# High part of the second half's exponentials: from a cast on VectorE to an activation on ScalarE

### Which function is being tuned?

```python
scores = jnp.einsum('bhqd,bhkd->bhqk', q, k) * scale
scores = jnp.where(causal[None, None], scores, -jnp.inf)
att = jax.nn.softmax(scores, axis=-1)
y = jnp.einsum('bhqk,bhkd->bhqd', att, v)
```

### What was edited?

ScalarE computes the high part of both halves from the score bank. The cast on VectorE is gone; the second half's extra exponential stands on ScalarE ahead of the one that writes `pT`.

```diff
-            def high_p(b):
-
-                ve.wait_ge(exp_done[1], at(b, 1))
-                ve.wait_ge(pv_done[1], b)
-                cp(ph[:, 0, H // 2:, :], pT[:, H // 2:, :]).then_inc(p_hi[1], 1)
-
...
                 row_max(b, 0)
-                if has_tail:
-                    high_p(o)
                 if has_front:
                     low_xT(n)
                 row_max(b, 1)
...
             stats(NB - 2, s_stats2)
-            high_p(NB - 1)
             low_p(ve, NB - 1, 1)
...
-            def exp_high(b):
-                sc.wait_ge(T_ready[0], at(b, 1))
-                sc.wait_ge(pv_done[0], b)
-                sc.activation(flat(ph[:, 0, 0:H // 2, :]), ring[0][:, :], ACT.Exp,
-                              bias=lift[:, :]).then_inc(p_hi[0], 1)
+            def exp_high(b, half):
+                sc.wait_ge(T_ready[half], at(b, 1))
+                sc.wait_ge(pv_done[half], b)
+                sc.activation(flat(ph[:, 0, 8 * half:8 * half + 8, :]), ring[half][:, :], ACT.Exp,
+                              bias=lift[:, :]).then_inc(p_hi[half], 1)
...
-                exp_high(b)
+                exp_high(b, 0)
                 exp(b, 0)
                 if has_tail:
                     save_ynT(o)
                 if has_front:
                     save_kT(n, 1 - p)
+                exp_high(b, 1)
                 exp(b, 1)
```

### Where does the old version spend its time?

How to read it: one execution, slowest core, us unless ns; L and a number is a source line. 1 busy time by engine, 2 the same in 40 slices (tenths; PEclk the granted TensorE clock), 3 DMA queues, 4 the chain that set the end, 5 groups by cost and what they waited for, 6 DMA issues and landing times. The chain is left out here.

```text
span 502.3 us, 10752 instructions
## 1 busy us (share of the span) xinstructions
PE 400.4 (80%) x3946; PEld 281.6 (56%) x3946; DVE 366.2 (73%) x815; ACT 242.4 (48%) x395; POOL 211.9 (42%) x161
## 2 busy tenths in 40 slices
PE   1295789999999999976733312999999999999993
PEld 1163467666677766754532211485766767585762
DVE  0094688999889889987779983476868777685741
ACT  1082266655556665542240000658494846749450
POOL 3006034434433343341494005165848466572613
PEclk9997799999999999998655555899999999999997
DMA  4575000000000000000004042027465472826303
GB/s 137 169 225 168 2 2 12 12 21 11 10 10 10 10 10 10 22 12 12 11 0 152 22 168 60 27 55 200 98 172 155 116 198 65 209 59 194 43 2 42
DMA packets 27966, 36.61 MB, mean 73 GB/s; under 512 B 3443, under 2 KB 24564, under 8 KB 27764
## 3 DMA queue, kind: packets, MB, share of 16 engines
q1 hardware_dynamic: 21794, 27.71, 17.2%
q0 software_dynamic: 6144, 8.52, 9.4%
HBM read 27.77 MB, written 8.45 MB: 72 GB/s over the span
## 5 line engine op out<-in xcount | busy, mean ns | idle before, releaser
L349 POOL TENSOR_TENSOR ph<-pT,ph 128x1024 f16<-128x1024 f32 x31 | 65.9, 2126 | 119.9 <-ACT pT L1149 89.4
L651 PE MATMUL ring<-kT,wh 128*128 128x512 f16 x384 | 87.8, 388 | 1.4 <-DVE kT L1055 1.4
L1279 POOL DMA_INDIRECT out<-parts,token_of x32 | 68.4, 2137 | 34.5 <-DVE parts L1071 30.2
L1272 POOL DMA_INDIRECT got<-token_rows,token_of x32 | 40.2, 1257 | 83.7 <-issue 39.4
L1060 DVE TENSOR_TENSOR xwin<-pT,xwin 128x512 f16<-128x512 f32 x64 | 44.2, 691 | 39.3 <-ACT pT L1242 39.2
L1237 ACT ACTIVATE xwin<-ring,b1e 128x512 f16<-128x512 f32 x64 | 44.0, 687 | 57.5 <-PE ring L651 56.1
L651 PEld LDWEIGHTS ring<-kT,wh 128*128 128x128 f16 x384 | 37.6, 99 | 46.0 <-issue 3.5
L1242 ACT ACTIVATE pT<-ring,b1e 128x512 f32<-128x512 f32 x64 | 43.5, 680 | 0.0
L670 PE MATMUL ring<-wh,xwin 128*128 128x256 f16 x384 | 43.2, 273 | 0.0
L782 DVE TENSOR_REDUCE negmax<-ring 128x8 f32<-128x1024 f32 x32 | 39.1, 1221 | 1.6 <-PE ring L488 1.6
L670 PEld LDWEIGHTS ring<-wh,xwin 128*128 128x128 f16 x384 | 37.5, 98 | 4.4
(11 more groups left out here) (205 smaller groups left out, 945.5 us busy)
## 6 DMA issues: line engine op xcount, KB each, us to landing
stage<-in_w SPq DMA_DIRECT2D x16, 1024.0 KB, 6.6
stage<-in_wdT SPq DMA_DIRECT2D x3, 1024.0 KB, 21.8
token_rows<-rows SPq DMA_DIRECT2D x1, 2112.0 KB, 8.0
out<-resid SPq DMA_DIRECT2D x16, 128.0 KB, 1.7
b<-in_b SPq DMA_DIRECT2D x1, 1024.0 KB, 5.7
xwin<-in_xwin SPq DMA_DIRECT2D x1, 736.0 KB
got<-token_rows,token_of POOLq DMA_INDIRECT x32, 3.2
out<-parts,token_of POOLq DMA_INDIRECT x32, 5.1
```

Of the source, the lines that this page charges most:

```text
L349: e.tensor_tensor(ph[:, 1, h, :], pT[:, h, :], ph[:, 0, h, :], ALU.subtract).then_inc(p_lo[half], 1)
L651: x = mm(o, W1[p][i][:, k, f * P:(f + 1) * P], gT[j][:, k, :], start=n == 0, stop=n == len(split_terms) - 1)
L1272: gp.indirect_dma_start(got[p][:, t, :], None, table, bass.IndirectOffsetOnAxis(ap=token_of[:, e, t:t + 1], axis=0)).then_inc(got_in, 16)
L1279: gp.indirect_dma_start(out_rows, bass.IndirectOffsetOnAxis(ap=token_of[:, e, t:t + 1], axis=0), contrib[:, t, :], None, compute_op=ALU.ad ...
```

### How fast was the old version?

| what | value |
|---|---|
| time, median of 3 (lowest to highest) | 503.27 us (502.29 to 503.95) |
| the profiled execution: its own time, its span | 504.48 us, 502.3 us |
| TensorE matmuls busy | 400.4 us, 80% |
| VectorE busy | 366.2 us, 73% |
| ScalarE busy | 242.4 us, 48% |
| GpSimd busy | 211.9 us, 42% |
| casts of `high_p`, 16 | 664 to 685 ns each, from 68.3 to 235.5 us |
| exponentials from a bank of 128x1024, float32 out, 32 | 1104 ns each |

### What was expected?

The prediction took a loop through engines, closed by the second score bank's release, to bound each step: 14 x 0.43 = 6.0 us plus about 0.4 us for the last step, 503.3 + 6.4 = 509.7 us, range 506.0 to 512.5 us.

### Faster or slower?

The edit cost 0.65% of the run time.

| what | before | after |
|---|---|---|
| time, median of 5 (lowest to highest) | 503.27 us (502.24 to 504.28) | 506.45 us (505.88 to 507.02) |
| the profiled execution: own time, span | 504.48, 502.3 us | 505.88, 504.0 us |
| VectorE busy | 366.2 us | 352.8 us |
| ScalarE busy | 242.4 us | 258.5 us |

The ratio after to before is 1.0065, with a 95% interval from 1.0044 to 1.0087: slower by 3.2 us, in the forecast direction and half as much as forecast. VectorE lost 13.4 us of work and ScalarE gained 16.1 us; the busy times alone do not tell the outcome.

The account below looks back on a forecast made before the run.

Parts of the forecast that it names:

- the bank coming free 1.0 us later: Second score bank: ScalarE's added 1.1 us exponential frees it about 1.0 us later; scores start near 123.75 instead of 122.81.
- the time saved on VectorE turn into a wait for the scores: VectorE, second row maximum: its scores come about 0.15 us later than now, so the removed 0.68 us cast becomes waiting.
- 0.53 us of slack ahead of the transpose of the maxima: TensorE's fixed-order queue: 0.53 us of slack before the transpose at 126.93 absorbs part of the 0.95 us delay.
- 0.43 us a step: Each full step: the delay left after the slack, 0.4 to 0.45 us, recurs; 14 x 0.43 = 6.0 us.
- 0.4 us for the last step: Last step, without qk and v: adds an exponential and saves a cast, about 0.4 us longer.
- The way to a faster kernel: Half 1's scores held by xhat transposes, not the bank: 0.55 us less per step, 7.7 us, 495.6 us; chance faster 0.07.

Follow-up runs that it names:

- the kernel before with the short low part: Against the kernel before, VectorE's cast kept: GpSimd computes the low part of half 1 for one head of eight, others left zero; 495.19 us, ratio 0.9823.

### Why was the prediction right in its direction, and twice too large?

Forecast were 509.7 us (506.0 to 512.5); 506.45 us were measured. The mechanism held, and two terms of its sum were mis-sized.

The main cause: the extra exponential stands ahead of the one whose end frees the second score bank, and TensorE, which writes the next step's scores there, waits 1.01 us for it in every step. With this exponential added alone and VectorE's cast kept, a step takes 11.36 us, exactly as in the change (508.41 us against 504.25 us for the kernel before on that chip). With ScalarE's added microsecond spent on a copy of `pT` after the bank is free, a step takes 10.36 us and the kernel 492.35 us. With the cast removed and nothing put in its place, a step takes 10.36 us too. So the removal shortens the step of 11.09 us by 0.73 us, the hold of the bank then lengthens it by 1.00 us, and what is seen is the difference of 0.27 us. The two do not simply add: with the cast kept, the exponential also costs 0.27 us, since the longest path through the step sets its length, and the cast is not on it once TensorE waits for the bank.

- The prediction had the bank coming free 1.0 us later and the scores in it starting 0.95 us later. Right: they start 2.28 us after those of the first half, against 1.27 us before, 1.01 us more. The whole delay is passed on, since the scores had nothing to spare: in the kernel before they started 0.23 us after the bank's exponential ended (122.58 and 122.81), in the change 0.24 us after it (124.02 and 124.26).
- It had the time saved on VectorE turn into a wait for the scores. Right: 0.58 us in each step, ahead of the second row maximum.
- It gave TensorE 0.53 us of slack ahead of the transpose of the maxima, the instruction through which VectorE's result enters TensorE's queue. This is the step that failed in size. It was the idle time that the profile prints after the modelled end of the v projection's matmuls. But the transpose can start before that end: with nothing else to wait for it starts 0.66 us after the start of this group, in the change and in the run without the cast, while before it started 1.35 us after. The slack was 1.35 - 0.66 = 0.69 us.
- So it forecast 0.43 us a step. 1.01 - 0.69 leaves 0.32 us, and the next step's first exponential follows the transpose 0.05 us sooner (2.18 us after it, against 2.23 us). 0.27 us were measured, and 3.5 us from step 0 to step 14 where 6.0 us were forecast.
- It added 0.4 us for the last step. That sign was wrong. The last step has no v projection in TensorE's queue, so the path over VectorE counts: up to its first exponential it took 12.35 us before, 12.38 us with the addition alone and 11.92 us in the change. There the cast that stores the maxima, on VectorE, took 1.00 us before and 0.17 us in the change, which outweighs a second row maximum that starts 0.37 us later. And the end of the attention behind it, which lost a cast of 0.66 us on VectorE, went from 9.65 to 9.04 us. Together this gives back 1.0 us.
- 3.5 - 1.0 = 2.5 us, against 3.2 us between the medians, whose interval reaches from 2.2 to 4.4 us. The difference of 0.7 us lies within it.
- The way to a faster kernel was that the transposes of xhat, not the bank, hold the scores. The trace of the change excludes it: TensorE waits on the exponential for 1.01 us after these transposes. In the kernel before the two ended almost together: the transposes ended at 122.80, and the scores started at 122.81. But the gain that it named was there to be had. Without the cast and without the hold the kernel takes 490.96 us, 13.3 us less than before, where 7.7 us were named; and with the high part copied from `pT` after the release, a kernel that leaves nothing out, it takes 492.35 us, 11.9 us less. The fourteen steps give 10.4 us of the 13.3, 0.73 us each in place of 0.55 us; VectorE's path also shed a wait on GpSimd, which alone is worth 0.51 us a step. The last step and the end behind it, which the forecast gave no share, give 2.3 us; 0.6 us are left, within the interval of 1.5 us to either side.

Not tried: the two exponentials in the other order. The bank should be released no sooner, since both read it; no run shows it.

### What carries over to other kernels?

When work moves to an idle engine, look at what its instruction keeps occupied: here a second read of a bank of PSUM, the memory that TensorE writes to, delayed the bank's next writer, while the same work from a copy in SBUF, after the release, cost a step nothing (steps of 10.36 us against 11.36 us for the change). Take the slack of a queued TensorE instruction from start to start, against a place where it waits for nothing, and not from the idle time printed before it. And before a step is called bound by one engine, work out each path through it: the change exchanged a path of 11.09 us over VectorE's casts for one of 11.36 us over the bank, with TensorE's own queue of 10.36 us hidden beneath both.

### What did the runs show of the hardware?

A cast of 16 elements per partition took 680 ns in the median of the kernel before and 175 ns in the change. In the kernel before, fifteen of the sixteen ended within 0.04 us of the end of an instruction of GpSimd; the first, with none beside it, took 174 ns. VectorE's timeline of one step:

```profile
114.89 0.68 DVE L790 CAST mst<-negmax 128x16 bf16<-128x16 f32 x1
```

and GpSimd's of the same stretch:

```profile
113.42 2.13 POOL L349 TENSOR_TENSOR ph<-pT,ph 128x1024 f16<-128x1024 f32 x1 [2.05 <-DVE ph L776]
```

GpSimd ends at 115.55 and the cast at 115.57. The last of these casts took 1.00 us and ended at 226.40, with GpSimd's instruction ending at 226.38. With GpSimd's instruction cut to 0.43 us all sixteen casts take 174 to 177 ns. The three summaries of this cast (min/median/max in ns), of the kernel before:

```profile
L790 DVE CAST mst<-negmax x16: 174/680/1004, 59.6 to 225.4; 128x16 bf16<-128x16 f32 x16
```

of the change:

```profile
L784 DVE CAST mst<-negmax x16: 174/175/176, 59.5 to 228.5; 128x16 bf16<-128x16 f32 x16
```

and of the kernel before with the short low part:

```profile
L790 DVE CAST mst<-negmax x16: 174/175/177, 60.1 to 218.1; 128x16 bf16<-128x16 f32 x16
```

The Trainium skill, "SBUF — State Buffer", section "Who interferes with whom", says that a cast on VectorE can take both of its port pairs, one of which it shares with GpSimd, and that whichever issues first keeps the shared pair for its whole instruction while the other fully blocks. The traces agree, down to a cast of 16 elements: GpSimd's instruction started at 113.42, 1.47 us ahead of the cast at 114.89, and the cast ended 0.02 us after it.

ScalarE's exponentials of 128x1024 are shown with 1.10 to 1.11 us each, but two in a row start 1.00 to 1.01 us apart (121.92 and 122.92 in the change). The bank came free later by this second number.
